# Four more state-query products on GpSimd, and new orders on every engine

## What was changed

GpSimd makes eight of the 32 products instead of four: (0, 3), (0, 6), (1, 1), (1, 3) and (1, 7) are added and (1, 2) goes back to VectorE. No function changes. The order of calls is new on all four compute engines; the diff is cut to the list, GpSimd's order, ScalarE's order at the start of the last group's wide layers, and VectorE's and TensorE's orders in the first part. In the cut-out parts only the order of the calls differs.

```diff
@@ -44,7 +44,7 @@
-POOL_READS = ((1, 2), (1, 5), (2, 2), (2, 5))
+POOL_READS = ((0, 3), (0, 6), (1, 1), (1, 3), (1, 5), (1, 7), (2, 2), (2, 5))
...
@@ -377,20 +377,24 @@
 
             constants()
             attend_residual(0)
+            read_state(0, 3)
+            read_state(0, 6)
+            passed_weights()
             inverse_std(0, 0)
-            passed_weights()
-            read_state(1, 2)
+            read_state(1, 1)
             attend_residual(1)
             inverse_std(1, 0)
+            read_state(1, 3)
             read_state(1, 5)
+            read_state(1, 7)
             inverse_std(2, 0)
+            attend_residual(2)
+            read_state(2, 2)
             inverse_std(0, 1)
-            read_state(2, 2)
             low_product(0, 0)
             low_product(0, 1)
             inverse_std(1, 1)
             read_state(2, 5)
-            attend_residual(2)
             low_gelu(0, 1, 0)
             low_gelu(0, 1, 1)
             low_gelu(0, 1, 2)
...
@@ ScalarE, around the third and last group @@
             high_x3(3)
+            silu(3, 0)
             narrow_out(2)
-            silu(3, 0)
+            high_product(3, 0)
             silu(3, 1)
-            high_product(3, 0)
             silu(3, 2)
             high_product(3, 1)
             silu(3, 3)
...
@@ -1034,8 +1038,8 @@
                                         hid_parts[layer][0][:, m, :].bitcast(F32),
                                         ALU.subtract).then_inc(low_dve[layer], 1)
 
+            first_steps(0)
             top_logit()
-            first_steps(0)
             first_steps(1)
             first_low(0)
             shifted_logits()
@@ -1046,162 +1050,158 @@
             scan(0, 2)
             read_state(0, 0)
             read_state(0, 1)
+            read_state(0, 2)
+            low_values(0, 1)
             scan(0, 3)
-            low_values(0, 1)
             route_on(0)
-            read_state(0, 2)
-            read_state(0, 3)
             scan(0, 4)
             scan(0, 5)
             route_on(1)
             read_state(0, 4)
+            route_on(2)
+            scan(0, 6)
             read_state(0, 5)
-            scan(0, 6)
             scan(0, 7)
-            read_state(0, 6)
+            route_on(3)
+            value_steps(1)
+            route_on(4)
             read_state(0, 7)
-            value_steps(1)
-            route_on(2)
+            route_on(5)
             direct_product(0)
-            route_on(3)
+            route_on(6)
+            route_on(7)
             low_values(1, 0)
             low_values(1, 1)
             norm_sum(0, 0)
-            route_on(4)
             norm_stats(0, 0)
-            route_on(5)
             norm_moments(0, 0)
-            route_on(6)
             norm_varied(0, 0)
-            route_on(7)
             scan(1, 0)
             norm_shift(0, 0)
+            direct_product(1)
+            read_state(1, 0)
             value_steps(2)
-            read_state(1, 0)
             scan(1, 1)
             scan(1, 2)
-            direct_product(1)
             norm_sum(1, 0)
             norm_stats(1, 0)
+            read_state(1, 2)
             norm_moments(1, 0)
             norm_varied(1, 0)
             scan(1, 3)
             norm_shift(1, 0)
-            read_state(1, 1)
             scan(1, 4)
             scan(1, 5)
-            read_state(1, 3)
+            read_state(1, 4)
             scan(1, 6)
-            read_state(1, 4)
+            low_values(2, 0)
             scan(1, 7)
             mask_gram(0)
+            scan(2, 0)
+            top_remainder()
             read_state(1, 6)
-            low_values(2, 0)
-            read_state(1, 7)
+            residual_of_metric(0)
             low_values(2, 1)
-            residual_of_metric(0)
-            scan(2, 0)
+            direct_product(2)
             norm_sum(2, 0)
-            top_remainder()
             norm_stats(2, 0)
+            rounding_flag()
             norm_moments(2, 0)
-            rounding_flag()
             norm_varied(2, 0)
-            direct_product(2)
+            scan(2, 1)
+            norm_shift(2, 0)
+            read_state(2, 0)
+            read_state(2, 1)
             norm_sum(0, 1)
-            norm_shift(2, 0)
+            scan(2, 2)
+            low_x3(0)
             norm_stats(0, 1)
...
                 replicate(1, 1)
+                transposes(0, 0)
                 replicate(1, 2)
-                transposes(0, 0)
-                sum_query(1)
                 routed(0)
+                sum_query(2)
+                attend(1, 0)
+                attend(1, 1)
                 replicate(1, 3)
                 replicate(1, 4)
-                sum_query(2)
-                attend(1, 0)
+                attend(1, 2)
+                flag_sum()
                 replicate(1, 5)
-                attend(1, 1)
+                replicate(1, 6)
                 transposes(0, 1)
-                attend(1, 2)
-                replicate(1, 6)
+                attend(1, 3)
                 heads_of(0)
                 replicate(1, 7)
-                attend(1, 3)
                 gram_of(0)
-                attend(1, 4)
-                mix(0)
-                attend(1, 5)
-                through_metric(0)
-                flag_sum()
                 replicate(2, 0)
                 replicate(2, 1)
+                mix(0)
+                through_metric(0)
+                replicate(2, 2)
                 metric_out(0)
+                attend(1, 4)
+                attend(1, 5)
                 attend(1, 6)
+
+            def with_weights(form):
+                exact[0] = form
                 attend(1, 7)
                 attend_direct(1)
-                replicate(2, 2)
+                replicate(2, 3)
                 transposes(0, 2)
                 attend(2, 0)
...
```

More of the change, by code:

```diff
@@ L420, in _ @@
             low_gelu(2, 1, 2)
+            low_gelu(2, 2, 0)
             inverse_std(2, 3)
-            low_gelu(2, 2, 0)
             low_gelu(2, 2, 1)
-            inverse_std(3, 1)
-            centre_last(1)
-            scale_last(1)
             low_product(3, 0)
             low_product(3, 1)
+            low_gelu(3, 1, 0)
+            centre_last(1)
+            low_gelu(3, 1, 1)
+            inverse_std(3, 1)
+            low_gelu(3, 1, 2)
+            scale_last(1)
             inverse_std(3, 2)
-            low_gelu(3, 1, 0)
-            low_gelu(3, 1, 1)
-            low_gelu(3, 1, 2)
             low_gelu(3, 2, 0)
@@ L626, in _ @@
             routing(2)
+            routing(3)
             high_values(0, 1)
-            routing(3)
             projected(3)
             projected(4)
-            sum_low_halves(0)
-            round_weights(0)
             projected(5)
             projected(6)
-            projected(7)
+            round_weights(0)
+            sum_low_halves(0)
             high_values(1, 0)
@@ L638, in _ @@
             sum_low_halves(1)
+            projected(7)
             projected(8)
@@ L645, in _ @@
             silu_table(1)
+            sum_low_halves(2)
             projected(11)
+            norm_out(1, 0)
             high_values(2, 0)
-            sum_low_halves(2)
-            high_values(2, 1)
-            norm_out(1, 0)
             move_x2(0)
             move_heads(0)
+            high_values(2, 1)
+            round_weights(1)
             move_mixed(0)
-            round_weights(1)
+            round_weights(2)
             norm_out(2, 0)
             high_x3(0)
-            norm_out(0, 1)
             silu(0, 0)
             silu(0, 1)
+            silu(0, 2)
+            norm_out(0, 1)
+            high_product(0, 0)
             move_x1(1)
-            high_product(0, 0)
             high_product(0, 1)
-            silu(0, 2)
             silu(0, 3)
+            high_values(3, 0)
             high_product(0, 2)
             high_product(0, 3)
+            high_gelu(0, 1, 0)
+            whole_gelu(0, 1, 0)
+            keep_residual(0)
             norm_out(1, 1)
             move_x2(1)
[L669 to L672, removed]
             high_gelu(0, 1, 1)
             whole_gelu(0, 1, 1)
+            move_heads(1)
+            high_gelu(0, 1, 2)
             high_values(3, 1)
-            high_gelu(0, 1, 2)
-            move_mixed(1)
             whole_gelu(0, 1, 2)
-            round_weights(2)
             high_gelu(0, 1, 3)
             whole_gelu(0, 1, 3)
-            keep_residual(0)
+            move_mixed(1)
             high_gelu(0, 2, 0)
@@ L694, in _ @@
             silu(1, 0)
+            move_x1(2)
             silu(1, 1)
-            move_x1(2)
             high_product(1, 0)
+            high_product(1, 1)
             silu(1, 2)
             silu(1, 3)
-            high_product(1, 1)
             high_product(1, 2)
             high_product(1, 3)
+            move_x2(2)
+            high_gelu(1, 1, 0)
+            move_heads(2)
+            high_gelu(1, 1, 1)
+            whole_gelu(1, 1, 0)
```

(206 more changed lines are left out.)

33 lines of the change are left out of this document (14 added, 19 removed).

## What the kernel has to compute

```python
vq = x @ vq_w.T;  v, q = split(vq);  k = sigmoid(x @ key_w.T + key_b)     # 16 heads of 8
kv[t] = k[t] * kv[t-1] + (1 - k[t]) * outer(v[t])                          # scan over time
x = layernorm(x + (einsum('nthd,nthde->nthe', q, kv) @ out_w.T + out_b))   # norm 0
x = layernorm(x + (x @ W[idx] + b[idx]))           # idx: argmax of noisy logits, norm 1
p = x @ proj;  y = ((p @ metric) @ p.T) @ p        # per head
x = layernorm(x + (y @ mixer_w.T + mixer_b))       # norm 2
h = silu(tlin(x, w1)) * tlin(x, w2)                # 128 -> 512, ternary weights
h = gelu(tlin(h, h1));  h = gelu(tlin(h, h2))      # 512 -> 512, twice
x = layernorm(x + tlin(h, w3))                     # norm 3
```

## Baseline

| | before |
|---|---|
| time, median of 3 runs | 192.02 us (191.69 to 192.2) |
| the profiled execution, its own time | 191.49 us |
| its span in the trace | 189.7 us |
| TensorE busy (PE) | 173.7 us, 92% of the span |
| VectorE busy (DVE) | 144.8 us, 76% |
| ScalarE busy (ACT) | 124.3 us, 65% |
| GpSimd busy (POOL) | 69.9 us, 37% |
| chain that ended last, by engine | PE 66%, DVE 22%, issue 6%, ACT 3% |

### One profiled run, no edit

The page is one execution under the profiler, slowest core; times in us unless marked ns, Lnnn a source line. Parts: engine busy times, 40 slices in busy tenths (PEclk is TensorE's granted clock), DMA queues, the critical chain, the costliest instruction groups (busy, mean ns, idle before and its releaser), DMA issues.

```text
span 189.7 us, 2901 instructions
## 1 busy us (share of the span) xinstructions
PE 173.7 (92%) x957; PEld 138.0 (73%) x957; DVE 144.8 (76%) x371; ACT 124.3 (65%) x207; POOL 69.9 (37%) x65
## 2 busy tenths in 40 slices
PE   7899999799869999999999999999899999799940
PEld 6455773589748888898788998787788876476930
DVE  0699999999999999899999966748723664972271
ACT  3896677964057698827887332678976587985720
POOL 1020003730124549355033236272538256572520
PEclk9999999999999999999999999999999999999996
DMA  4869402010000002000000000000001000101002
GB/s 117 260 187 426 207 2 83 16 41 3 0 0 0 5 0 55 0 3 0 0 0 2 3 0 0 0 3 0 2 0 57 3 2 0 55 0 55 0 3 59
DMA packets 6704, 7.83 MB, mean 41 GB/s; under 512 B 544, under 2 KB 5664, under 8 KB 6432
## 3 DMA queue, kind: packets, MB, share of 16 engines
q1 hardware_dynamic: 6688, 7.63, 12.2%
HBM read 6.58 MB, written 1.05 MB: 40 GB/s over the span
## 4 chain that ended last, share of the span: by engine, by line
PE 66%; DVE 22%; issue 6%; ACT 3%; POOL 1%; POOLq 0%; DVEq 0%; ACTq 0%
PE c_bank L1430 37%; DVE state L878 8%; PE y_bank L1335 7%; PE b_bank L1364 5%; DVE read L888 3%; PE b_bank L1359 3%; PE sum_bank L1430 2%; DVE stats L923 2%; PE rep_bank L1322 2%; PE c_bank L1266 2%; PE b_bank L1430 1%; PE b_bank L1391 1%; DVE direct L866 1%; PE y_bank L1342 1%; PE c_bank L1272 1%
## 5 line engine op out<-in xcount | busy, mean ns | idle before, releaser
L878 DVE TENSOR_TENSOR_SCAN state<-rep_bank,keep 128x256 f32<-128x256 f32 x62 | 38.5, 671 | 0.1
L347 POOL TENSOR_TENSOR rstd<-varied,power 128x4 f32<-128x4 f32 x15 | 15.7, 1045 | 56.9 <-DVE varied L937 56.8
L1335 PEld LDWEIGHTS y_bank<-attend_pack,read 128*128 128x128 f32 x256 | 32.0, 192 | 3.4 <-DVE read L888 1.8
L1335 PE MATMUL y_bank<-attend_pack,read 128*128 128x128 f32 x256 | 33.1, 276 | 0.4 <-DVE read L888 0.2
L591 ACT ACTIVATE hid<-c_bank,scales_pack 128x512 f32<-128x512 f32 x31 | 21.2, 685 | 0.0
L1430 PE MATMUL c_bank<-hid_even_high,hidden_rounded 128*128 128x512 f32 x64 | 19.7, 419 | 1.0 <-ACT gate L574 0.9
L356 POOL TENSOR_TENSOR hid_odd_low<-hid,hid_odd_high 128x512 fp32r<-128x512 f32 x12 | 16.1, 1350 | 9.5 <-ACT hid L591 9.5
L888 DVE TENSOR_TENSOR read<-state,query 128x512 f32<-128x512 f32 x28 | 18.8, 688 | 0.1
L585 ACT ACTIVATE hid_odd_high<-c_bank,scales_pack 128x512 fp32r<-128x512 f32 x16 | 11.1, 691 | 11.6 <-PE c_bank L1430 11.4
L1430 PE MATMUL c_bank<-hid_odd_low,hidden_rounded 128*128 128x512 f32 (+1 forms) x64 | 18.1, 391 | 0.4 <-DVE hid_odd_low L1033 0.4
L1430 PE MATMUL c_bank<-hid_even_low,hidden_rounded 128*128 128x512 f32 x64 | 18.4, 396 | 0.0
(11 more groups left out here) (195 smaller groups left out, 368.5 us busy)
## 6 DMA issues: line engine op xcount, KB each, us to landing
hidden_pack<-hidden SPq DMA_DIRECT2D x2, 1024.0 KB, 10.0
xt<-x_tok SPq DMA_DIRECT2D x4, 256.0 KB, 2.8
xT_lent<-x_chan SPq DMA_DIRECT2D x3, 256.0 KB, 4.8
mlp_pack<-mlp SPq DMA_DIRECT2D x1, 768.0 KB, 7.0
out<-xT_lent SPq DMA_DIRECT2D x3, 256.0 KB, 2.3
attend_pack<-attend SPq DMA_DIRECT2D x1, 640.0 KB, 4.6
metric_pack<-metric SPq DMA_DIRECT2D x1, 448.0 KB, 5.6
xT_lent<-x_chan SPq DMA_DIRECT2D x2, 128.0 KB, 2.7
```

The costliest lines, as they stand in the source:

```text
L347: nc.gpsimd.tensor_tensor(rstd[n][:], varied[n][:], power[:], ALU.pow).then_inc(ln_rstd[n], 1)
L878: ins = nc.vector.tensor_tensor_scan(state[:, e % STATES, at], rep_bank[e % 2][:, at], keep[:, a * T + s * SEQ:a * T + (s + 1) * SEQ], 0.0 ...
L1335: ins = nc.tensor.matmul(y1_bank[:, tile(j)], read[:, e % READS, tile(j)], out_w_rep_sb[:, e, :], start=(e == 0 and j == 0), stop=False, s ...
```

## On the chip

The edit saved 0.52% of the run time.

The changed kernel takes 190.67 us (median of 22 runs, 189.9 to 191.86) against 191.93 us for the kernel before, run beside it. The ratio is 0.9948, with a 95% interval of 0.9927 to 0.9968: about 1.0 us faster, of the 2.3 us that were forecast. (The medians are 1.26 us apart; the ratio leaves out the four runs of the kernel before that fell in a slower state.) The profiled execution took 191.1 us and its span is 189.2 us (before: 191.49 and 189.7 us).

A forecast was written before the change was run, and what follows sets the result against it. VectorE was taken to set the pace for the first 60 us, then TensorE, busy without a gap. Terms: 2.2 + 0.5 - 0.4 = 2.3 us less, giving 189.7 us, range 187.8 to 191.8 us.

The forecast's parts named there:

- That VectorE sets the pace for 60 us: First 60 us: VectorE is busy 19.79 and 19.70 of 20 us, while TensorE has 1.7 and 2.1 us to spare.
- That what is gained there arrives at the end: From 60 us TensorE is gapless; the first part's gain arrives if TensorE's work moves up into some 4 us of idle.
- The price of a product: First part: one moved product costs VectorE 0.69 us and GpSimd 1.46 us.
- That the first gate and up products of the wide layers start about 2.2 us earlier: Start of the wide layers: with four products off VectorE, their first gate and up products start about 2.2 us earlier.
- VectorE's freed 2.5 us: First part: four products taken off VectorE, estimated at 0.63 us each because back-to-back instructions overlap, 2.5 us together.
- Contention of 0.4 us: VectorE beside GpSimd: a subtraction took 0.68 us alone, 1.77 us beside GpSimd; twice the GpSimd products are allowed 0.4 us.
- Few waits: GpSimd's products: four state buffers leave about four scans before a buffer is needed, so few waits; no size given.
- The 0.5 us of the moved table load: End of the later part: moving the 1.28 us table load before the narrow product's scaling may give some 0.5 us.
- That the later part stays as it is: Later part: its new orders keep TensorE's work as it is, apart from the table load moved at its end.

## Review

### Why the prediction was wrong

The direction was right and the size was not: 2.3 us less were forecast, and the kernel is about 1.0 us faster by the ratio of 0.9948 (interval 0.9927 to 0.9968; medians 190.67 and 191.93 us). The direction was in part luck: the prediction gave the gain to the four products taken off VectorE and took the new orders as neutral, but the products alone gain nothing.

- **That VectorE sets the pace for 60 us** was right for the kernel before, whose chain of waits stands on VectorE from 8 to 55.8 us with one stop of 1.17 us on TensorE. It is no longer so after the change, where the chain stands on TensorE from 47.31 us to the wide layers. **That what is gained there arrives at the end** was right: the first hidden product of the wide layers, at which TensorE has done equal work, starts 0.94 us earlier, and TensorE's last transposition 0.77 us earlier.
- **The price of a product**, 0.69 us on VectorE and 1.46 us on GpSimd, was right: 0.68 and 1.43 us after the change.
- **That the first gate and up products of the wide layers start about 2.2 us earlier is the step that failed.** It took nearly all of VectorE's freed 2.5 us as time of the chain, and the new orders as neutral. The term measured 0.94 us: the first gate product starts 0.04 us earlier, with one more of TensorE's additions (`attend`, 0.89 us) done ahead of it, and the first hidden product behind both starts 0.94 us earlier. The runs show three things in the place of the 2.2 us. First, a queue: the new order of GpSimd puts the sum of the routed weights, which waits for a transfer, ahead of the power of the first norm (its inverse standard deviation), and VectorE waits 0.79 us for that power; this gave back what the first group's two products had brought (0.83 us). With these two calls exchanged alone the first hidden product came 0.61 us earlier and the kernel took 190.09 us (0.9897 of before, interval 0.9845 to 0.9950, which overlaps that of the changed kernel). Second, the products aren't a gain by themselves: moved alone, with every old order kept, the kernel took 192.10 us (1.0007 of before), since two VectorE instructions stood behind GpSimd products for 0.9 and 1.0 us and a scan waited 0.49 us for its input. Third, the chain of the first group through its norms is bound by VectorE only in places: when three local moves took those two collisions out, the kernel took 191.51 us (0.9981 of before, interval 0.9950 to 1.0013), and VectorE stood 1.25 us for TensorE ahead of the third norm.
- **Contention of 0.4 us**, as a tax that grows with the number of GpSimd products, was wrong in kind. In the changed kernel no VectorE instruction of the first 60 us is stretched, as its scans run beside GpSimd's products; a single exchanged pair of VectorE calls brings a product back to 1.67 us and costs 0.74 us between the first norm's last step on VectorE and the first hidden product. It is a matter of which instruction meets which and when: the meetings in these runs cost from 0.25 to 1.1 us, and an instruction that meets none costs nothing.
- **"Few waits"** was right for the products (no matmul of TensorE and no scan waits for a product of GpSimd; one weight load stands 0.8 us for one) and missed the one for the power, which stands behind a transfer in the same queue.
- **The 0.5 us of the moved table load** came to 0.13 us: the load of ScalarE's function table starts 2.33 us earlier and the last group's first silu 2.21 us earlier, but the lead over the kernel before went from 0.74 us at the last transposition ahead of that group to only 0.87 us at its first hidden product, because the products and high parts that follow each silu took over the chain there.
- **That the later part stays as it is** was nearly right: the lead shrank from 0.94 to 0.74 us between 65 and 154 us; TensorE has a new wait there of 0.5 us for a low part on VectorE.

The main cause of the measured outcome is therefore the pair of products and orders. The products alone change nothing (1.0007), the orders alone cost 1.5% (1.0148, interval 1.0099 to 1.0198; the five products were put back on VectorE at places of our choice), and together they bring 0.5%. Two reasons are seen in the traces. The new orders keep GpSimd's products beside VectorE's scans; one such place was tested, and losing it cost 0.74 us of the lead. And they let TensorE add the second group's last products where it had waited 1.3 us for ScalarE's part of the third norm; this is read from the rows, and no run changed the order of TensorE alone. That the gain is 1.0 and not 2.3 us is for 0.6 us the queue on GpSimd; the cause of the other 0.7 us is not shown by a run. The rows name two candidates: VectorE has one product more ahead of the second norm's shift (which comes 0.6 us later than before, counted from the first scan), and the routing steps now stand in front of the first norm and no longer in the gaps between its instructions.

### What to carry to other kernels

Before work is moved from VectorE to GpSimd, look at what VectorE runs in each slot that GpSimd will fill: beside a scan or a norm's statistics the product cost nothing here (two scans kept their 1.27 us, four statistics their 0.87 us), beside a VectorE product with two SBUF operands one of them waited for the other (1.67 us instead of 0.68 us). Then read GpSimd's order as a queue: an instruction that waited for a transfer held up a ready power by 0.94 us, so a short instruction that the chain needs goes ahead of it. And count freed time on a busy engine only up to the next point at which the chain leaves that engine.

### What the runs showed of the hardware that wasn't expected

- Exclusion reaches small instructions too, even those that read one tensor: a scalar step of 128x8 took 1.14 us beside a GpSimd product and 0.21 us without, and a variance of 128x4 took 0.43 us instead of 0.17 us beside GpSimd's sum of the routed weights. Scans (one operand in PSUM, one in SBUF) kept their 1.26 us per pair beside GpSimd's products.
- The time that a GpSimd product stands is inside its record: it took 1.27 us in most places and 1.64 to 1.78 us where it began while VectorE was in an instruction with two SBUF operands.
- The routed weights landed 0.74 us apart in two executions with the same routing time (weights used 20.05 and 19.31 us after the first scan, the index ready at 15.69 us in both), and the order of the changed kernel passes that on to the first norm.
